# First value products placed ahead of the query products on TensorE and VectorE

## What was changed

On both engines the block of the first pair of values moves ahead of the block of the query. On TensorE it then follows the output products, and the query is followed by the transposes; on VectorE it follows the output sum, and the query's copy is followed by the reciprocal of the first head. What is computed, the buffers and the semaphore waits of every block stay the same.

```diff
@@ VectorE
                 if exists(d) and exists(u):
                     output(d)
+                if exists(u):
+                    values(u, 0)
                 if exists(s):
                     wait(dve, offset_ready, span(s))
                     centre(s, QUERY)
                 if exists(c):
                     inverse(c, 0)
                 if exists(d) and not exists(u):
                     output(d)
-                if exists(u):
-                    values(u, 0)
                 if s == 0:
                     sums(u)
```

## The computation

```python
unary = softmax(x @ unary_w.T + unary_b, axis=1).reshape(bs * 2, -1, 1)
query = (x @ wq_w.T + wq_b).reshape(bs * 2, -1, 64)     # key, value alike
mu_query = query - query.mean(axis=1, keepdims=True)    # mu_key alike
pair = softmax(einsum('bnd,bmd->bnm', mu_query, mu_key) / sqrt(64), axis=2)
out = ((unary + pair) @ value).reshape(bs, -1, 128) + x @ res_w.T + res_b
```

## The kernel as it stood

| | |
|---|---|
| median of 3 runs | 424.59 us (423.26 to 424.84) |
| profiled execution | 424.59 us, span 422.8 us on its slowest core |
| spans of the 8 cores | 419.7 to 422.8 us |
| busy: TensorE products, weight loads | 410.7 us (97%), 362.7 us (86%) |
| busy: VectorE | 359.6 us (85%) |
| busy: ScalarE, GpSimd | 298.9 us (71%), 301.5 us (71%) |
| TensorE's share of the chain that ended last | 88% |

### Profiler output for the unedited kernel

The page is one execution under the profiler, slowest core; times in us unless marked ns, Lnnn a source line. Parts: engine busy times, 40 slices in busy tenths (PEclk is TensorE's granted clock), DMA queues, the critical chain, the costliest instruction groups (busy, mean ns, idle before and its releaser), DMA issues.

```text
span 422.8 us, 13500 instructions; the slowest of 8 cores (419.7 to 422.8 us)
## 1 busy us (share of the span) xinstructions
PE 410.7 (97%) x4828; PEld 362.7 (86%) x4828; DVE 359.6 (85%) x818; ACT 298.9 (71%) x1342; POOL 301.5 (71%) x581
## 2 busy tenths in 40 slices
PE   8899999999999999999999999999999999999985
PEld 7776889898998989899899889989999898777874
DVE  1888888988899898998889889898889988677785
ACT  5845767866786686777678667767767866777883
POOL 5913878778768777877777787687778777666672
PEclk9999999999999999999999999999999999999999
DMA  7436666666655677656657756566765635455673
GB/s 183 130 85 162 151 168 160 188 162 182 184 145 164 175 194 177 168 152 172 173 166 198 175 161 191 150 161 168 199 176 162 166 91 138 127 149 152 144 188 118
DMA packets 104948, 68.26 MB, mean 161 GB/s; under 512 B 71857, under 2 KB 88498, under 8 KB 104882
## 3 DMA queue, kind: packets, MB, share of 16 engines
q1 hardware_dynamic: 104882, 67.40, 59.9%
HBM read 17.04 MB, written 16.78 MB: 80 GB/s over the span
## 4 chain that ended last, share of the span: by engine, by line
PE 88%; DVE 5%; ACT 3%; POOL 2%; issue 1%; DMA 1%; POOLq 0%; DVEq 0%; SPq 0%
PE s_banks L569 15%; PE o_bank L605 15%; PE t_banks L583 12%; PE qk_bank L544 9%; PE vru_banks L555 7%; PE qk_bank L545 6%; PE vru_banks L556 6%; PE qk_bank L546 6%; PE vru_banks L557 6%; ACT attn L338 3%; DVE vr L403 2%; POOL attn L282 1%; PE t_banks L530 1%; DVE neg_max L416 1%; DVE qk L387 1%
## 5 line engine op out<-in xcount | busy, mean ns | idle before, releaser
L282 POOL TENSOR_SCALAR attn<-attn,row_inv,unary 128x128 f32<-128x128 f32 x504 | 218.9, 451 | 99.0 <-DVE row_inv L422 99.0
L338 ACT ACTIVATE attn<-s_banks,neg_max 128x128 f32<-128x128 f32 x472 | 166.2, 378 | 94.7 <-DVE neg_max L416 93.8
L338 ACT ACTIVATION_READ_ACCUMULATOR attn<-s_banks,neg_max 128x1 f32 x472 | 102.3, 217 | 0.0
L387 DVE TENSOR_TENSOR qk<-qk_bank,offset 128x512 f32<-128x512 f32 x128 | 88.1, 688 | 14.2 <-PE qk_bank L546 5.5
L416 DVE TENSOR_REDUCE neg_max<-s_banks 128x4 f32<-128x512 f32 x118 | 75.9, 685 | 21.6 <-PE s_banks L569 21.6
L271 POOL TENSOR_TENSOR x_lo<-x_in,x_hi 128x512 fp32r<-128x512 f32 x64 | 81.6, 1279 | 14.8 <-ACT x_hi L314 14.8
L403 DVE TENSOR_TENSOR vr<-vru_banks,bvru 128x512 f32<-128x512 f32 x120 | 81.2, 677 | 4.5 <-PE vru_banks L557 3.1
L605 PE MATMUL o_bank<-v,attn_t 128*64 128x64 f32 x2048 | 73.8, 225 | 1.1 <-ACT attn_t L332 0.7
L605 PEld LDWEIGHTS o_bank<-v,attn_t 128*64 128x64 f32 x2048 | 65.0, 138 | 11.1 <-issue 4.6
L555 PE MATMUL vru_banks<-wvru_hi,x_lo 128*128 128x258 f32 x240 | 68.9, 287 | 2.1 <-DVE u_logit L409 1.4
L332 ACT COPY attn_t<-t_banks 128x512 f32<-128x512 f32 x123 | 68.4, 635 | 2.2 <-PE t_banks L583 2.2
(11 more groups left out here) (65 smaller groups left out, 438.7 us busy)
## 6 DMA issues: line engine op xcount, KB each, us to landing
x_in<-x SPq DMA_DIRECT2D x64, 256.0 KB, 3.2
qk<-qk SPq DMA_DIRECT2D x128, 128.0 KB, 2.9
v<-vr SPq DMA_DIRECT2D x128, 128.0 KB, 2.8
out<-o_sb SPq DMA_DIRECT2D x64, 256.0 KB, 2.7
wvru<-w_vru SPq DMA_DIRECT2D x1, 129.0 KB, 2.0
wqk<-w_qk SPq DMA_DIRECT2D x1, 128.0 KB, 4.0
b_row<-b_vru SPq DMA_DIRECT2D x1, 1.0 KB
bqk<-b_qk SPq DMA_DIRECT2D x1, 2.0 KB, 4.2
```

Source lines behind the costliest of these rows:

```text
L282: last = nc.gpsimd.tensor_scalar(attn[:, c % ATTN_RING, g, b, :], attn[:, c % ATTN_RING, g, b, :], row_inv[:, c % ROW_RING, g, b:b + 1], u ...
L338: last = nc.scalar.activation(attn[:, c % ATTN_RING, g, b, :], score_banks(c)[:, g * BANK + b * N:g * BANK + (b + 1) * N], ACT.Exp, bias=n ...
L387: nc.vector.tensor_tensor(qk[:, s % QK_RING, which, :, 0:NH + 1:2, :].rearrange("p b g f -> p g b f"), qk_bank[:, :].rearrange("p (b g f) ...
```

## Forecast, written ahead of the run

TensorE was taken to bound the steady stage, at 6.08 us a step. The key's 0.15 us lateness plus 0.08 for release and weight load, 0.23 us over 56 steps, added 13 us: 437 us predicted, range 429 to 443.

## Measured

New time over old: 1.0408, so slower.

The changed kernel takes 441.88 us (median, 440.42 to 441.96) against 424.59 us for the kernel before in the same rounds: ratio 1.0408, 95% interval 1.0371 to 1.0445, 17.3 us slower. Medians here leave out the few runs in which cores of a die were in a slower state; with the one such run, 447.6 us, the kernel before would stand at 424.71 us. In the profiled execution (440.42 us) the slowest core has a span of 438.6 us, the granted clock of all eight cores is 0.998 to 1.0, and the instruction count is the same 13500.

What follows compares the result with a forecast made beforehand.

Steps and rivals of the forecast that it cites:

- The cause: Steady stage, bank shared by query and key: 0.71 us of values ahead of the query exceed the copy's 0.56 us slack.
- The price of a steady step: TensorE, key after the transposes: 0.15 us late plus about 0.08 for release and weight load, 0.23 us a step.
- The 0.08: Before the key on TensorE: release and a weight load that can't be hidden, perhaps 0.08 us a step, an estimate.
- 56 x 0.23: All steps but the last eight, which have no values: 56 steps pay 0.23 us each, 13 us.
- VectorE's order: VectorE after the output sum ends at 204.86: the values' copy of 0.66 us fits before the query's, so no cost.
- GpSimd's later release: GpSimd before its weighting: release some 0.7 us later, absorbed by about 1.4 us of idle time a step.
- The way to a faster kernel: Behind the output products: values avoid the query's extra 0.11 us, 6 us saved, ending at 418.5 us; faster given 0.04.

## Afterwards

### Why the prediction was right, and where it was off

**The cause was right.** The prediction said that query and key share a bank, that the key may start only when VectorE has copied the query out, that this copy had 0.56 us to spare, and that putting 0.71 us of value products ahead of the query uses that up. This is the main cause of the measured outcome, 441.88 us against 424.59 us: in the changed kernel TensorE idles 0.22 us before the key's weight load in every ordinary step, released by the query's copy, and a step takes 6.33 us in place of 6.08. With the same change and the key moved behind the second pair of values, so that the copy is done 0.63 us ahead of it, the kernel took 424.94 us, the time of before. With only half the products moved, 0.36 us, the ordinary step stayed at 6.08 us.

**The price of a steady step was right.** 0.15 us of lateness and 0.08 us for release and weight load, 0.23 us, were expected; 0.25 us was measured (12.55 us over 50 steps). The 0.08 was a guess worked out from no row. In one step of the changed kernel the copy ended at 209.05, 0.16 us after the key was due (0.80 us behind the start of the transposes, at 208.89); the weight load followed 0.05 us later, and the key's first pass then took 0.03 us longer than before.

**The term that was mis-sized is the count: "56 x 0.23", as if the first steps were like the others.** In the first five steps there are no output products, and in the first four no transposes of the attention, so nothing stands between query and key once the values are gone: TensorE idles 0.85 to 1.04 us before the key in steps 0 to 3, and up to 0.94 us before the first values, whose bank is still being read. The stretch that holds these steps, from the product of the means to the first output product, took 27.67 us in place of 23.48, 4.19 us more where 5 x 0.23 = 1.2 us had been counted. That is most of the distance from 437 to 441.88 us. With the change made only from step 4 on, the stretch took 23.57 us and the kernel 437.56 us.

**VectorE's order was rightly held harmless, by a narrow margin, and did more than that.** The prediction said that the values' copy of 0.66 us fits in front of the query's, and counted only the end of the output sum before it. It does fit: the query's copy starts 0.11 us after the query's last pass with either order. But the values' copy also waits for the last value product and is followed by the copy of the logits, 0.15 us, which the prediction left out; VectorE was done with both 0.01 us before the query's copy began. That it fits is luck. With TensorE's order alone, VectorE's as before, the kernel took 446.42 us: then the values' copy ends late, and the weight loads of the second pair of values, which uses the same banks, idle too (12.1 us in 46 places between 50 and 350 us, most of it hidden: a step is 0.08 us longer). With VectorE's order alone, TensorE's as before, the query's copy falls behind and the kernel took 472.22 us.

**GpSimd's later release was rightly called absorbed.** The prediction said that GpSimd, which weights the attention after VectorE's reciprocal, would start some 0.7 us later and had 1.4 us of idle time a step for it. With the key moved behind the second values the reciprocal is as late, and the kernel took 424.94 us: nothing is lost.

**The way to a faster kernel did not exist.** It rested on the query's block behind the output products taking 0.82 us against 0.71 us for three passes at the later spacing. Values and query together take 1.53 us in either order: behind the output products the values took 0.83 us and the query, now later, 0.70. Whichever block follows the output products has the slow start.

The Trainium skill, Perfetto Trace Analysis, section Matmuls, says that independent matmul groups should rotate through different PSUM banks so that the copy of one overlaps the products of the next. The traces agree as far as they go: with the one bank for query and key, what hides the copy of 0.69 us is whatever stands between the two. No run here gives them two banks.

### What to carry to other kernels

When two blocks take turns in one buffer, what matters is not how full the engine is but what stands between them: count the work between the first block and the second, and subtract the copy and the hand-offs. Here that slack was 0.56 us, and both reorders tried fit it: 0.36 us moved cost next to nothing per step, 0.71 us cost 0.25. Move the reader's order together with the writer's: both moved took 441.88 us, the writer alone 446.42, the reader alone 472.22. And count the first turns of a pipeline apart: the blocks that give cover in the steady stage are missing there, and five of them cost as much as 17 steady ones (4.19 / 0.25).

### What the runs showed that was not expected

In the steady stage TensorE's busy time doesn't show the wait at all. Busy time of each engine from 100 to 200 us (TensorE, its weight loads, VectorE, ScalarE, GpSimd, granted clock, DMA share, GB/s), first the kernel before, then the changed one:

```profile
100.00:200.00 100.00, 100.00 (x1211) 90.41 (x1210) 89.95 (x205) 72.83 (x320) 75.67 (x145) 1.00 0.64 171
```

```profile
100.00:200.00 100.00, 100.00 (x1179) 86.66 (x1181) 87.63 (x197) 68.93 (x297) 74.66 (x143) 1.00 0.71 164
```

Both are busy for 100.00 of 100 us, though the changed kernel loses 0.21 us between transposes and key in every ordinary step; the products merely are fewer (1179 against 1211), and the share of the weight loads falls from 90.41 to 86.66. There the idle time stands at the weight load, 0.22 us before the key's, or in the distance between two starts. The Trainium skill, Perfetto Trace Analysis, section Identifying the Most-Contended Engine, says that matmul busy time is no good measure of how close TensorE is to its limit, and names the weight loads' busy share as one to use instead; these two rows agree.

The hand-offs between the engines are short. Where VectorE stood idle, in the run with TensorE's order alone, its copy of the query started 0.11 us after the end of the query's last pass (211.67 to 211.78); the ends of products are modelled by the profile. In the changed kernel it took 0.05 us from the end of the copy to the key's weight load (209.05 to 209.10).
